# Who makes the low half of a split product: GpSimd from a second copy, or VectorE straight from PSUM

## The chip, the cores and the metric

One NeuronCore of a Trainium2 chip runs the whole program. The metric is the device time of one execution in microseconds (us). Engines are named as in the profile: PE is TensorE, DVE VectorE, ACT ScalarE, POOL GpSimd, SP the queue that issues most DMAs.

## The reference

```
x = x + segment_sum((layernorm(x) @ W)[dst] * edge_weight, src)   # x: 12500 x 256, 200000 edges
x = x + top1_moe_ffn(layernorm(x))                                # 8 experts, 256 -> 1024 -> 256, fp32
```

`layernorm(x) @ W` is called the support. The change touches only how the support is brought from PSUM to DRAM.

## The kernel before, in words

The program has three stages. The **front** (about the first 455 us) makes the support and sorts the edges into buckets. The **message stage** gathers support rows per edge, weights and sums them. The **routing and FFN stage** follows. PE, DVE, ACT, POOL and SP each run a program of their own, in an order written by hand, and meet at semaphores.

The front runs over 112 chunks of edges, in 7 sweeps of 16, each sweep two halves of 8 chunks (k = 0 to 7). In the shadow of 7 of the 8 chunks of a half one block of 128 rows of x is turned into support, 98 blocks in all. What follows is per chunk, k being its number in the half:

- PE (`sort_chunks`): the start matmuls (L1579, L1580), the product of the block before this one, `x_times_w` (L1596, four matmul passes in the trace, into PSUM bank 6), then in chunks 0 to 3 two `prefix` sums (L1548) for the next half, with the transpose of the present block (L1588, bank 5) between them, in chunk 4 `totals` (L1556), in chunk 6 `offsets` (L1561), in chunk 7 `steps` (L1566), then the row matmul (L1631, waits for DVE's `ridge`) and the reduction (L1639).
- DVE (`sort_chunks`): in chunks 0 to 3 two one-hots (L858), then `prod` (L945), `ridge` (L950), `zread` (L919, reads PE's reduction of the chunk before), and in chunks 4 to 7 small work for the next half: `bn_stats` (L967) in chunks 4 and 5, `count_rows` (L880 to L885) in 5, `place_buckets` (L891 to L899, needs `offsets`) in 6, `take_step` (L903) and the norm's scale in 7.
- ACT (`support`): in chunks 0 to 3 two evictions of prefix sums (L1330), the starts (L1365), the transposed block (L1392), then `store_block` (L1355, L1356) for the block before, then the normalisation of the next block (L1345).

A block's product P is stored as two halves, high and low: `sout[:, at, 0:D]` is P rounded to fp32r, `sout[:, at, D:2D]` is P minus that. ACT evicts P twice, rounded into `sout` (L1355) and whole into `swhole` (L1356), and then raises `s_high`. POOL waits for `s_high`, subtracts (L673, `support_low`) and raises `s_S`. The product of block n waits, by `since(pe, s_high, n)`, until block n - 1 has been read out of bank 6. SP stores seven blocks at a time once `s_S` has counted them. `swhole` has two slots, so ACT also waits on `s_S` for the block two before. Block numbers here are those within a half, 0 to 6: the product of block b stands in PE's chunk b + 1 (that of block 6 in chunk 0 of the next half). A time written X3 is the start of the product in chunk 3.

Of the kernel before, what the change touches and what calls it, by code (L numbers as in the profile page):

```python
# [5 lines left out]
def bass_gnn_then_top1_ffn(  # L6
# [16 lines left out]
    f32 = mybir.dt.float32  # L23
# [5 lines left out]
    ALU = mybir.AluOpType  # L29
    ACT = mybir.ActivationFunctionType  # L30
    AX = mybir.AxisListType

    P = 128
    N, D = x.shape
# [10 lines left out]
    BLOCKS = -(-N // P)  # L45
    LASTROWS = N - (BLOCKS - 1) * P
    GB = 7
# [30 lines left out]
    SWEEPS = CH // SWEEP  # L78
# [5 lines left out]
    BU = 2 * GB  # L84
# [26 lines left out]
    with ctx:  # L111
# [3 lines left out]
        def sem(name):  # L115
            return ctx.enter_context(nc.semaphore(name))
# [54 lines left out]
        def sb_in(stack, name, shape, dt=f32):  # L171
            return stack.enter_context(nc.sbuf_tensor(name, shape, dt))

        front_low = ExitStack()
# [2 lines left out]
        wR = sb_in(front_low, "wR", [P, TC, P])  # L177
        xin = sb_in(front_low, "xin", [P, 2 * GB, D])
        sout = sb_in(front_low, "sout", [P, 2 * GB, 2 * D], f32r)
        swhole = sb_in(front_low, "swhole", [P, 2, D])  # L180
        front_low.close()
        front_mid = ExitStack()
        tmp_f = sb_in(front_mid, "tmp_f", [P, TILES])
# [97 lines left out]
        ps = ctx.enter_context(nc.psum_tensor("ps", [P, 8, 512], f32))  # L281
# [51 lines left out]
        s_high = sem("s_high")  # L333
        s_S = sem("s_S")
# [22 lines left out]
        a_taken = sem("a_taken")  # L357
# [52 lines left out]
        def since(eng, semaphore, count):  # L410

            if isinstance(count, int) and count <= 0:
                return
            eng.wait_ge(semaphore, count)
# [20 lines left out]
        def turns(eng, n, body):  # L435

            body(0)
            with eng.Fori(1, n - 1) as it:
                body(it)
            body(n - 1)  # L440
# [175 lines left out]
        def _(pool):  # L616
# [47 lines left out]
            pool.tensor_copy(last_h[:, :], ident[:, P - 1:P]).then_inc(s_const, 1)  # L664


            def support_low(it):
                for h in range(2):
                    for j in range(GB):
                        n = it * BU + h * GB + j  # L670
                        pool.wait_ge(s_high, n + 1)
                        at = h * GB + j
                        pool.tensor_tensor(out=sout[:, at, D:2 * D], in0=swhole[:, at % 2, :], in1=sout[:, at, 0:D].bitcast(f32),  # L673
                                           op=ALU.subtract).then_inc(s_S, 1)
            turns(pool, SWEEPS, support_low)

            def add_rows(col, rows, done):

                pool.sem_inc(s_taken, 1)
                pool.indirect_dma_start(out=acc0, out_offset=bass.IndirectOffsetOnAxis(ap=col, axis=0),  # L680
                                        in_=rows, in_offset=None, compute_op=ALU.add).then_inc(done, 16)
# [111 lines left out]
        def _(dve):  # L793
# [128 lines left out]
            def place_rows(at):  # L922
                dve.wait_ge(b_row, at * HALF + HALF)
                nc.vector.tensor_tensor(place[:, bass.ds(at * HALF * PL, HALF * PL)], ps[:, 4, 0:HALF * PL],
                                        planeno[:, :, :].rearrange("p c r -> p (c r)"), ALU.add).then_inc(b_place, 1)

            def sort_chunks(it):
                head = isinstance(it, int) and it == 0
                last = isinstance(it, int) and it == SWEEPS - 1
                for i in range(SWEEP):  # L930
                    c = it * SWEEP + i
                    h, k = i // HALF, i % HALF
                    ahead = not (last and h == 1)
                    if ahead and k < HALF // 2:
                        for n in range(2 * k, 2 * k + 2):

                            one_hot(it * SWEEP + (h + 1) * HALF + n, (1 - h) * HALF + n, a_oh)
                    if k == 0 and not (head and i == 0):
                        place_rows(it * 2 + h - 1)

                    dve.wait_ge(m_off, it * 2 + h + 1)
                    dve.wait_ge(b_start, c + 1)

                    since(dve, b_red, c - 1)
                    nc.vector.tensor_tensor(ohb[:, i, :, :], ohb[:, i, :, :],  # L945
                                            start_h[:, i % 2, :].rearrange("p (a b) -> p a b", a=1).to_broadcast([P, CT, BLOCKS]),
                                            ALU.mult).then_inc(b_prod, 1)

                    since(dve, b_row, c - 1)
                    nc.vector.tensor_scalar(ridge[:, i % 2, :], iota_r[:, :], excl[:, bass.ds(c, 1)], None, ALU.is_ge).then_inc(b_ridge, 1)  # L950
                    if not (head and i == 0):
                        zread(c - 1, (i + 1) % 2)

                    if not ahead:
                        continue
                    g, o = it * 2 + h + 1, 1 - h
                    if k == 5:
                        count_rows(it * 2 + h + 1)
                    if k == 6:
                        place_buckets(it * 2 + h + 1)  # L960
                    if k == 4:
                        dve.wait_ge(s_xin[o], (it + (h + 1) // 2) * 16 + 16)
                        if last:
                            dve.wait_ge(s_xtail, 32)
                    if 4 <= k < 6:
                        for j in range(4 * k - 16, min(4 * k - 12, GB)):
                            nc.vector.bn_stats(stats[:, o, j, :], xin[:, o * GB + j, :])  # L967
                    if k == 5:
                        dve.drain()
                        for j in range(GB):  # L970
                            nc.vector.bn_aggr(mv[:, o, j, :], stats[:, o, j, :])
                        dve.drain()
                        nc.vector.tensor_scalar(ve[:, o, :], mv[:, o, :, 1], EPS, None, ALU.add).then_inc(s_var, 1)
                    if k == 7:
                        take_step(it * 2 + h + 1)
                        norm_scale(g, o)
            turns(dve, SWEEPS, sort_chunks)
            zread(CH - 1, (CH - 1) % 2)
            place_rows(CH // HALF - 1)


            link(nc.vector.tensor_scalar(tot[:, :], excl[:, :], float(CROWS), None, ALU.is_gt))
# [337 lines left out]
        def _(act):  # L1320
# [26 lines left out]
            def store_block(n, g2, h, j):  # L1347

                act.wait_ge(s_sp, n + 1)
                if j == 0:  # L1350
                    since(act, s_st[h], g2 * 16)

                since(act, s_S, n - 1)
                act.sem_inc(a_taken, 1)
                nc.scalar.activation(sout[:, h * GB + j, 0:D], ps[:, 6, 0:D], ACT.Copy)  # L1355
                nc.scalar.activation(swhole[:, (h * GB + j) % 2, :], ps[:, 6, 0:D], ACT.Copy).then_inc(s_high, 1)  # L1356

            normed(0, 0, 0, 0)

# [168 lines left out]
        def _(pe):  # L1528
# [62 lines left out]
            def x_times_w(n, r):  # L1591
                pe.wait_ge(s_xts, n + 1)

                since(pe, s_high, n)
                for k in range(KD):
                    done = nc.tensor.matmul(ps[:, 6, 0:D], xTs[:, r * KD + k, :], Ws[:, k, :], start=k == 0, stop=k == KD - 1)  # L1596
                done.then_inc(s_sp, 1)
# [257 lines left out]
```

## Time and profile before

| | |
|---|---|
| median of 3 runs | 2866.66 us (2864.19 to 2869.06) |
| the profiled execution | 2864.28 us, its span 2862.1 us |
| PE busy over the span | 2591.4 us, 91% |
| DVE busy | 2229.3 us, 78% |
| ACT busy | 1078.2 us, 38% |
| POOL busy | 1394.2 us, 49% |
| stretch 200 to 300 us (front) | PE 86.27, DVE 86.84, ACT 49.57, POOL 22.81 us busy; granted clock 0.97 |

The granted clock is TensorE's, as a share of full speed. The median of the runs lies 2.4 us above the profiled execution, and the profiled execution 2.2 us above its span.

### The profile page before, as it was taken

How to read it: one execution, taken by the hardware profiler on the slowest of the kernel's cores; microseconds unless marked ns; L12 is line 12 of the kernel's file. 1: busy time of each engine (PE TensorE's matmuls, PEld its weight loads, DVE VectorE, ACT ScalarE, POOL GpSimd, SP SyncE). 2: the span in 40 equal slices, each digit the busy share in tenths (PEclk: the TensorE clock that was granted, in tenths of full speed). 3: DMA queues.
4: the chain of work that ended last, by engine and by line, in shares of the span. 5: the costliest groups of instructions: out<-in, count | busy, mean ns of one | idle time of the engine just before them, and what ended most of it. 6: DMA issues, size and time to landing. Idle time of an engine off the chain costs nothing.

```text
span 2862.1 us, 61675 instructions
## 1 busy us (share of the span) xinstructions
PE 2591.4 (91%) x18983; PEld 2305.8 (81%) x18984; DVE 2229.3 (78%) x6085; ACT 1078.2 (38%) x2261; POOL 1394.2 (49%) x1365
## 2 busy tenths in 40 slices
PE   2888887999999999799999999999996999999996
PEld 2677776888888888688888888888895878878885
DVE  7888887888888888588888988888554677766675
ACT  0454554666666666300000000000263544554453
POOL 1122223666666666655555555555276243332333
PEclk7899998999999999899999999999855999999998
DMA  4478786999999999998888887888743131220221
GB/s 123 173 267 306 269 319 256 355 359 356 359 357 356 354 362 356 344 373 293 266 267 265 268 264 263 269 262 268 243 165 109 44 113 47 75 79 27 79 76 40
DMA packets 277508, 674.24 MB, mean 236 GB/s; under 512 B 44619, under 2 KB 112860, under 8 KB 277327
## 3 DMA queue, kind: packets, MB, share of 16 engines
q0 software_dynamic: 145920, 469.77, 46.3%
q1 hardware_dynamic: 131407, 202.33, 20.6%
q8 instruction: 80, 1.31, 0.2%
q14 instruction: 101, 0.83, 0.1%
HBM read 351.44 MB, written 376.23 MB: 254 GB/s over the span
## 4 chain that ended last, share of the span: by engine, by line
PE 75%; ACT 9%; DVE 8%; issue 4%; DMA 2%; DVEq 1%; POOL 1%; SPq 0%; ACTq 0%; POOLq 0%
PE ps L1712 30%; PE ps L1680 14%; PE ps L1816 8%; PE ps L1803 6%; ACT msg L1418 5%; PE ps L1669 4%; PE ps L1596 3%; PE ps L1548 3%; PE ps L1765 2%; PE ps L1658 2%; PE ps L1749 1%; ACT h L1500 1%; DMA fin_rows<-buf 1%; ACT hT L1506 1%; PE ps L1639 1%
## 5 line engine op out<-in xcount | busy, mean ns | idle before, releaser
L1712 PE MATMUL ps<-msg 128*128 128x256 f32 x3920 | 848.6, 380 | 15.8 <-DVE msg L1103 15.8
L1712 PEld LDWEIGHTS ps<-msg 128*128 128x128 f32 x3920 | 746.3, 190 | 117.9 <-DVE msg L1103 16.0
L710 POOL DMA_INDIRECT msg<-bounce,take_ring x490 | 489.6, 999 | 356.9 <-issue 353.7
L692 POOL DMA_INDIRECT bounce<-msg,put x448 | 483.9, 1080 | 243.7 <-issue 124.4
L1680 PE MATMUL ps<-win,oht 128*128 128x256 f32 x3584 | 543.5, 294 | 48.5 <-ACT msg L1418 48.5
L1418 ACT ACTIVATE msg<-ps 128x512 f32<-128x512 f32 x896 | 487.4, 596 | 239.2 <-PE ps L1680 239.2
L1103 DVE TENSOR_SCALAR msg<-iota,codes,msg 128x128 f32<-128x128 f32 x1960 | 551.2, 355 | 18.0
L1680 PEld LDWEIGHTS ps<-win,oht 128*128 128x128 f32 x3584 | 458.3, 190 | 94.1 <-ACT msg L1418 85.8
L1066 DVE TENSOR_SCALAR oht<-ps,iota_p 128x512 fp32r<-128x512 f32 x448 | 305.4, 744 | 118.5 <-PE ps L1669 117.5
L1324 ACT ACTIVATE sd<-ve 128x7 f32<-128x7 f32 x28 | 6.0, 214 | 883.0 <-DVE ve L811 883.0
L1816 PE MATMUL ps<-w2p,hT 128*128 128x256 f32 x2304 | 297.3, 288 | 14.1 <-DVE hT L1277 13.9
L1816 PEld LDWEIGHTS ps<-w2p,hT 128*128 128x128 f32 x2304 | 285.3, 195 | 23.4 <-DVE hT L1277 21.3
L1803 PE MATMUL ps<-fxT,w1p 128*128 128x512 f32 x1152 | 272.9, 397 | 15.1 <-issue 11.4
L784 POOL DMA_INDIRECT out_dram<-res,fidx x128 | 141.3, 1104 | 293.4 <-DVE res L1301 234.0
L1803 PEld LDWEIGHTS ps<-fxT,w1p 128*128 128x128 f32 x1152 | 219.3, 192 | 61.9 <-issue 12.1
L673 POOL TENSOR_TENSOR sout<-swhole,sout 128x256 fp32r<-128x256 f32 x98 | 84.7, 865 | 359.9 <-ACT swhole L1356 359.9
L1500 ACT ACTIVATE h<-ps,b1s 128x512 f32<-128x512 f32 x192 | 133.0, 692 | 265.2 <-PE ps L1803 210.4
L1277 DVE TENSOR_TENSOR hT<-h,hT 128x512 fp32r<-128x512 f32 x192 | 128.2, 692 | 115.0 <-ACT hT L1506 112.4
L1099 DVE TENSOR_SCALAR codes<-msg,used 128x4 f32<-128x4 f32 x490 | 121.9, 249 | 63.5 <-DMA msg<-bounce,take_ring 38.8
L1506 ACT ACTIVATE hT<-ps,b1s 128x512 fp32r<-128x512 f32 x192 | 132.9, 692 | 0.0
L759 POOL DMA_INDIRECT buf<-xr,slots x98 | 96.0, 980 | 70.6 <-DVE slots L1222 45.6
L1548 PEld LDWEIGHTS ps<-ohb,from_h 128*128 128x128 f16 x1568 | 84.2, 102 | 55.0 <-issue 25.6
(225 smaller groups left out, 3215.8 us busy)
## 6 DMA issues: line engine op xcount, KB each, us to landing
bounce<-zero SPq DMA_DIRECT2D x13, 3612.0 KB, 15.2
win<-support_dram SPq DMA_DIRECT2D x112, 256.0 KB, 6.0
support_dram<-sout SPq DMA_DIRECT2D x14, 1792.0 KB, 13.7
buf<-zero SPq DMA_DIRECT2D x13, 1280.0 KB, 18.0
fin_rows<-buf SPq DMA_DIRECT2D x32, 520.0 KB, 3.7
xin<-in_x_dram SPq DMA_DIRECT2D x13, 896.0 KB, 6.1
xr<-in_x_dram SPq DMA_DIRECT2D x13, 896.0 KB, 19.3
out_dram<-xr SPq DMA_DIRECT2D x13, 896.0 KB
```

Source lines behind the costliest of these rows:

```text
L692: pool.indirect_dma_start(out=bounce, out_offset=bass.IndirectOffsetOnAxis(ap=put[:, k, r:r + 1], axis=0), in_=msg[:, k * PL + r, :], in_o ...
L710: pool.indirect_dma_start(out=msg[:, slot, :], out_offset=None, in_=bounce, in_offset=bass.IndirectOffsetOnAxis(ap=take_ring[:, i // GB, i ...
L1066: nc.vector.tensor_scalar(oht[:, k % 2, q * K4:(q + 1) * K4, :].rearrange("p c m -> p (c m)"), ps[:, 1 + q, :], iota_p[:, 0:1], None, ALU. ...
L1103: done = nc.vector.tensor_scalar(oh2(slot)[:, k, :], iota_1[:, :], codes[:, i % 2, j, k:k + 1], msg[:, slot, K4 * D + K4 + k:K4 * D + K4 + ...
L1418: nc.scalar.activation(msg[:, k * PL + pair // 2, pair % 2 * 2 * D:(pair % 2 + 1) * 2 * D], ps[:, 5 + pair % 2, :], ACT.Copy).then_inc(g_m ...
L1500: nc.scalar.activation(h32[:, f % 4, :], ps[:, HB[f % 4], :], ACT.Relu, bias=b1s[:, bass.ds(e, 1), f])
L1506: nc.scalar.activation(hT[:, 0, f, :], ps[:, HB[f % 4], :], ACT.Relu, bias=b1s[:, bass.ds(e, 1), f]).then_inc(f_hs, 1)
L1548: done = nc.tensor.matmul(ps[:, 0, 0:BLOCKS], from_h[:, :], ohb[:, r, t, :], start=t == 0, stop=t == CT - 1)
L1680: done = nc.tensor.matmul(ps[:, 5 + pair % 2, i * D:(i + 1) * D], oht[:, k % 2, pair * 2 + i, :], win[:, k, part * D:(part + 1) * D], star ...
L1712: done = nc.tensor.matmul(ps[:, i % 2, 0:D], oh2(slot)[:, k, :], msg[:, slot, k * D:(k + 1) * D], start=j == 0 and k == 0, stop=j == BPL - ...
L1803: last = nc.tensor.matmul(ps[:, HB[f % 4], :], w1p[e][:, a, k, f * P:(f + 1) * P], fxT[:, b, k, :], start=k == 0 and a + b == 0, stop=k == ...
L1816: last = nc.tensor.matmul(ps[:, 5 + i // 2, i % 2 * D:(i % 2 + 1) * D], hT[:, a, f, i * P:(i + 1) * P], w2p[e][:, b, f, :], start=f == 0 a ...
```

## The change

The second eviction, its tile and POOL's subtraction are gone. DVE subtracts instead, with PSUM bank 6 as one input and the rounded half as the other. Each subtraction is written into DVE's own order, as the first instruction of a chunk: chunks 2 to 7 take blocks 0 to 5 of the half, and chunk 1 takes block 6 of the half before. The last block's follows the loop. The product of the next block now waits for the subtraction (`s_S`) instead of the eviction (`s_high`).

```
@@ -177,7 +177,6 @@
         wR = sb_in(front_low, "wR", [P, TC, P])
         xin = sb_in(front_low, "xin", [P, 2 * GB, D])
         sout = sb_in(front_low, "sout", [P, 2 * GB, 2 * D], f32r)
-        swhole = sb_in(front_low, "swhole", [P, 2, D])
         front_low.close()
         front_mid = ExitStack()
         tmp_f = sb_in(front_mid, "tmp_f", [P, TILES])
@@ -664,16 +663,6 @@
             pool.tensor_copy(last_h[:, :], ident[:, P - 1:P]).then_inc(s_const, 1)
 
 
-            def support_low(it):
-                for h in range(2):
-                    for j in range(GB):
-                        n = it * BU + h * GB + j
-                        pool.wait_ge(s_high, n + 1)
-                        at = h * GB + j
-                        pool.tensor_tensor(out=sout[:, at, D:2 * D], in0=swhole[:, at % 2, :], in1=sout[:, at, 0:D].bitcast(f32),
-                                           op=ALU.subtract).then_inc(s_S, 1)
-            turns(pool, SWEEPS, support_low)
-
             def add_rows(col, rows, done):
 
                 pool.sem_inc(s_taken, 1)
@@ -924,6 +913,10 @@
                 nc.vector.tensor_tensor(place[:, bass.ds(at * HALF * PL, HALF * PL)], ps[:, 4, 0:HALF * PL],
                                         planeno[:, :, :].rearrange("p c r -> p (c r)"), ALU.add).then_inc(b_place, 1)
 
+            def low_part(n, at):
+                dve.wait_ge(s_high, n + 1)
+                nc.vector.tensor_tensor(sout[:, at, D:2 * D], ps[:, 6, 0:D], sout[:, at, 0:D].bitcast(f32), ALU.subtract).then_inc(s_S, 1)
+
             def sort_chunks(it):
                 head = isinstance(it, int) and it == 0
                 last = isinstance(it, int) and it == SWEEPS - 1
@@ -931,6 +924,10 @@
                     c = it * SWEEP + i
                     h, k = i // HALF, i % HALF
                     ahead = not (last and h == 1)
+                    if k == 1 and not (head and h == 0):
+                        low_part(it * BU + h * GB - 1, (h * GB - 1) % BU)
+                    if k > 1:
+                        low_part(it * BU + h * GB + k - 2, h * GB + k - 2)
                     if ahead and k < HALF // 2:
                         for n in range(2 * k, 2 * k + 2):
 
@@ -977,6 +974,7 @@
             turns(dve, SWEEPS, sort_chunks)
             zread(CH - 1, (CH - 1) % 2)
             place_rows(CH // HALF - 1)
+            low_part(BLOCKS - 1, (BLOCKS - 1) % BU)
 
 
             link(nc.vector.tensor_scalar(tot[:, :], excl[:, :], float(CROWS), None, ALU.is_gt))
@@ -1349,11 +1347,7 @@
                 act.wait_ge(s_sp, n + 1)
                 if j == 0:
                     since(act, s_st[h], g2 * 16)
-
-                since(act, s_S, n - 1)
-                act.sem_inc(a_taken, 1)
-                nc.scalar.activation(sout[:, h * GB + j, 0:D], ps[:, 6, 0:D], ACT.Copy)
-                nc.scalar.activation(swhole[:, (h * GB + j) % 2, :], ps[:, 6, 0:D], ACT.Copy).then_inc(s_high, 1)
+                nc.scalar.activation(sout[:, h * GB + j, 0:D], ps[:, 6, 0:D], ACT.Copy).then_inc(s_high, 1)
 
             normed(0, 0, 0, 0)
 
@@ -1591,7 +1585,7 @@
             def x_times_w(n, r):
                 pe.wait_ge(s_xts, n + 1)
 
-                since(pe, s_high, n)
+                since(pe, s_S, n)
                 for k in range(KD):
                     done = nc.tensor.matmul(ps[:, 6, 0:D], xTs[:, r * KD + k, :], Ws[:, k, :], start=k == 0, stop=k == KD - 1)
                 done.then_inc(s_sp, 1)
```

DVE, first sweep, chunk 5 of the first half and the start of chunk 6. Before:

```order
L945 TENSOR_TENSOR ohb<-ohb,start_h 128x1372 [waits b_red,b_start,m_off]
L950 TENSOR_SCALAR ridge<-iota_r,excl 128x512 [waits b_row]
L919 TENSOR_REDUCE zsel<-ps 128x14 [waits b_red]
L880 TENSOR_SCALAR n_i<-tot 128x8 [waits a_totread]
L882 TENSOR_SCALAR n_i<-n_i 128x8 [waits m_up]
L884 CAST n<-n_i 128x8 [waits m_rows]
L885 CAST n_h<-n_i 128x8
L967 BN_STATS stats<-xin 128x6 x3
L971 BN_AGGR mv<-stats 128x2 x7
L973 TENSOR_SCALAR ve<-mv 128x7
L945 TENSOR_TENSOR ohb<-ohb,start_h 128x1372 [waits b_red,b_start,m_off]
```

and now (L942 is `prod`, L947 `ridge`, L908 `zread`, L869 to L874 `count_rows`, L918 the new subtraction):

```order
L918 TENSOR_TENSOR sout<-ps,sout 128x256 [waits s_high]
L942 TENSOR_TENSOR ohb<-ohb,start_h 128x1372 [waits b_red,b_start,m_off]
L947 TENSOR_SCALAR ridge<-iota_r,excl 128x512 [waits b_row]
L908 TENSOR_REDUCE zsel<-ps 128x14 [waits b_red]
L869 TENSOR_SCALAR n_i<-tot 128x8 [waits a_totread]
L871 TENSOR_SCALAR n_i<-n_i 128x8 [waits m_up]
L873 CAST n<-n_i 128x8 [waits m_rows]
L874 CAST n_h<-n_i 128x8
L964 BN_STATS stats<-xin 128x6 x3
L968 BN_AGGR mv<-stats 128x2 x7
L970 TENSOR_SCALAR ve<-mv 128x7
L918 TENSOR_TENSOR sout<-ps,sout 128x256 [waits s_high]
```

The subtraction stands ahead of `prod` in both chunks, each with a wait for ACT.

ACT, the same chunks 4 and 5 (L1334 and L1332 read the totals). Before:

```order
L1392 ACTIVATE xTs<-ps 128x256 [waits s_xt,s_sp]
L1334 ACTIVATE tot<-ps 98x8 [waits a_tot]
L1355 ACTIVATE sout<-ps 128x256 [waits s_sp,s_S]
L1356 ACTIVATE swhole<-ps 128x256
L1345 ACTIVATE xin<-xin,nmr,rs 128x256
L1365 ACTIVATE start_h<-ps 128x98 [waits b_z,b_prod]
L1392 ACTIVATE xTs<-ps 128x256 [waits s_xt,s_sp]
L1355 ACTIVATE sout<-ps 128x256 [waits s_sp,s_S]
L1356 ACTIVATE swhole<-ps 128x256
```

and now:

```order
L1386 ACTIVATE xTs<-ps 128x256 [waits s_xt,s_sp]
L1332 ACTIVATE tot<-ps 98x8 [waits a_tot]
L1350 ACTIVATE sout<-ps 128x256 [waits s_sp]
L1343 ACTIVATE xin<-xin,nmr,rs 128x256
L1359 ACTIVATE start_h<-ps 128x98 [waits b_z,b_prod]
L1386 ACTIVATE xTs<-ps 128x256 [waits s_xt,s_sp]
L1350 ACTIVATE sout<-ps 128x256 [waits s_sp]
```

The second eviction has gone, and with it ACT's wait on `s_S`.

PE, the start of a chunk with a product in it. Before:

```order
L1579 MATMUL ps<-upto,ident_h 128x98 [waits b_start]
L1580 MATMUL ps<-four_h,n_h 128x98
L1596 MATMUL ps<-Ws,xTs 128x256 [waits s_high,s_xts]
L1596 MATMUL ps<-Ws,xTs 128x256
L1548 MATMUL ps<-ohb,from_h 128x98 [waits a_upto,a_oh]
```

and now:

```order
L1573 MATMUL ps<-upto,ident_h 128x98 [waits b_start]
L1574 MATMUL ps<-four_h,n_h 128x98
L1590 MATMUL ps<-Ws,xTs 128x256 [waits s_S,s_xts]
L1590 MATMUL ps<-Ws,xTs 128x256
L1542 MATMUL ps<-ohb,from_h 128x98 [waits a_upto,a_oh]
```

Nothing moved; the product's wait changed from `s_high` to `s_S`.

## Rows read from the trace of the kernel before

**Rows 1.** Timeline, chunks 2 to 3 of a half: start us, duration us, engine, line
```profile
278.50 0.38 ACT L1355 ACTIVATE sout<-ps 128x256 fp32r<-128x256 f32 x1
278.78 0.38 ACT L1356 ACTIVATE swhole<-ps 128x256 f32<-128x256 f32 x1
...
279.30 1.10 PE L1596 MATMUL ps<-Ws,xTs 128*128 128x256 f32 x4 [0.17 <-ACT swhole L1356]
...
280.24 0.79 PE L1548 MATMUL ps<-ohb,from_h 128*128 128x98 f16 x14
...
280.77 1.64 DVE L858 TENSOR_TENSOR ohb<-iota_bh,key 128x1372 f16<-128x1372 f16 x2
...
281.46 0.79 PE L1548 MATMUL ps<-ohb,from_h 128*128 128x98 f16 x14 [0.20 <-ACT upto L1330]
...
283.24 1.10 PE L1596 MATMUL ps<-Ws,xTs 128*128 128x256 f32 x4
```

**Rows 2.** Timeline of the same half, chunk 4 to the next half's chunk 0
```profile
287.18 1.10 PE L1596 MATMUL ps<-Ws,xTs 128*128 128x256 f32 x4
287.37 1.40 DVE L967 BATCH_NORM_STATS2 stats<-xin 128x6 f32<-128x256 f32 x4
...
288.68 0.85 DVE L945 TENSOR_TENSOR ohb<-ohb,start_h 128x1372 f16<-128x1372 f16 x1
...
289.08 0.39 ACT L1355 ACTIVATE sout<-ps 128x256 fp32r<-128x256 f32 x1
...
290.01 0.56 DVE L880 TENSOR_SCALAR n_i<-tot  x1
...
292.43 1.10 PE L1596 MATMUL ps<-Ws,xTs 128*128 128x256 f32 x4 [0.38 <-ACT swhole L1356]
...
293.04 0.87 DVE L945 TENSOR_TENSOR ohb<-ohb,start_h 128x1372 f16<-128x1372 f16 x1
...
293.59 0.29 PE L1561 MATMUL ps<-n,before 128*128 x2
...
294.18 0.38 ACT L1355 ACTIVATE sout<-ps 128x256 fp32r<-128x256 f32 x1
...
295.05 0.60 DVE L899 TENSOR_TENSOR gap<-gap,excl  x1
...
295.58 0.86 DVE L945 TENSOR_TENSOR ohb<-ohb,start_h 128x1372 f16<-128x1372 f16 x1
...
296.83 0.27 PE L1631 MATMUL ps<-step_h,ridge 128*128 x4 [0.69 <-DVE ridge L950]
296.90 0.15 DVE L903 CAST step_h<-ps 128x8 f32 x1
...
297.82 1.12 PE L1596 MATMUL ps<-Ws,xTs 128*128 128x256 f32 x4
```

**Rows 3.** Costliest groups with shapes kept apart, DVE: busy us, mean ns
```profile
L1085 DVE TENSOR_TENSOR xr<-ps,xr 128x256 f32 x70 | 29.5, 421 | 38.8 <-PE ps L1712 38.8
```

**Rows 4.** Three DVE lines by source: minimum, median, maximum ns, first and last start
```profile
L950 DVE TENSOR_SCALAR ridge<-iota_r,excl x112: 340/347/890, 81.1 to 451.2; 128x512 f16<-128x512 f16 x112
...
L880 DVE TENSOR_SCALAR n_i<-tot x14: 172/558/564, 76.1 to 425.5; - x10, 128x8 int32<-128x8 f32 x4
...
L899 DVE TENSOR_TENSOR gap<-gap,excl x14: 166/599/720, 77.8 to 430.4; - x10, 128x8 f32<-128x8 f32 x4
```

**Rows 5.** One microsecond of an earlier half: busy of PE, PEld, DVE, ACT, POOL, clock
```profile
214.00:215.00 1.00, 0.25 (x6) 0.27 (x6) 1.00 (x5) 0.00 (x0) 0.00 (x0) 0.58 0.86 290
```

**Rows 6.** Timeline of PE: chunk 0's product, twelve halves apart
```profile
106.41 1.09 PE L1596 MATMUL ps<-Ws,xTs 128*128 128x256 f32 x4
...
433.41 2.04 PE L1596 MATMUL ps<-Ws,xTs 128*128 128x256 f32 x4
```

**Rows 7.** Timeline of the last half: two products in a row
```profile
442.19 1.10 PE L1596 MATMUL ps<-Ws,xTs 128*128 128x256 f32 x4 [0.38 <-ACT swhole L1356]
...
444.73 1.10 PE L1596 MATMUL ps<-Ws,xTs 128*128 128x256 f32 x4 [0.38 <-ACT swhole L1356]
```

More of the change, by code:

```diff
@@ L179, in bass_gnn_then_top1_ffn @@
         sout = sb_in(front_low, "sout", [P, 2 * GB, 2 * D], f32r)
-        swhole = sb_in(front_low, "swhole", [P, 2, D])
         front_low.close()
@@ L664, in _ @@
             pool.tensor_copy(last_h[:, :], ident[:, P - 1:P]).then_inc(s_const, 1)
[L667 to L675, printed above, removed]
             def add_rows(col, rows, done):
@@ L925, in place_rows, with low_part @@
                                         planeno[:, :, :].rearrange("p c r -> p (c r)"), ALU.add).then_inc(b_place, 1)
+            def low_part(n, at):
+                dve.wait_ge(s_high, n + 1)
+                nc.vector.tensor_tensor(sout[:, at, D:2 * D], ps[:, 6, 0:D], sout[:, at, 0:D].bitcast(f32), ALU.subtract).then_inc(s_S, 1)
             def sort_chunks(it):
@@ L933, in sort_chunks @@
                     ahead = not (last and h == 1)
+                    if k == 1 and not (head and h == 0):
+                        low_part(it * BU + h * GB - 1, (h * GB - 1) % BU)
+                    if k > 1:
+                        low_part(it * BU + h * GB + k - 2, h * GB + k - 2)
                     if ahead and k < HALF // 2:
@@ L979, in _ @@
             place_rows(CH // HALF - 1)
+            low_part(BLOCKS - 1, (BLOCKS - 1) % BU)
             link(nc.vector.tensor_scalar(tot[:, :], excl[:, :], float(CROWS), None, ALU.is_gt))
@@ L1351, in store_block @@
                     since(act, s_st[h], g2 * 16)
[L1353 to L1356, printed above, removed]
+                nc.scalar.activation(sout[:, h * GB + j, 0:D], ps[:, 6, 0:D], ACT.Copy).then_inc(s_high, 1)
             normed(0, 0, 0, 0)
@@ L1592, in x_times_w @@
                 pe.wait_ge(s_xts, n + 1)
-                since(pe, s_high, n)
+                since(pe, s_S, n)
                 for k in range(KD):
```

## The prediction

> **What bounds the kernel now.** I read the clock and span first, then busy time by stretch, then who waits for whom on PE, then the timeline of one half of a sweep. In the front PE and DVE are both busy about 87% of the time (86.27 and 86.84 of 100 us in the table above), so neither average says which one ends last. The timeline does, and it gives a different answer for the two parts of a half.
>
> In chunks 0 to 3 a ring through PE and ACT sets the pace. The product starts when ACT has ended the whole copy [rows 1]: the copy starts at 278.78 and lasts 0.38, so it ends at 279.16, and the product starts 0.14 later at 279.30. Then come the first prefix (280.24), the second prefix, which waits for an eviction of the first (281.46), and the two copies of the block. The next product starts at 283.24, so this chunk takes 3.94 us. DVE's two one-hots for the chunk began at 280.77. They last 1.64, and its other three instructions 1.32 (295.58 to 296.90 [rows 2]), so DVE has slack here and runs a chunk ahead.
>
> In chunks 4 to 7 DVE sets the pace. From the statistics at 287.37 to the step at 296.90 its instructions follow each other without an idle gap that the timeline shows, and the row matmul of chunk 7 waits 0.69 us for DVE's `ridge` [rows 2]. The product of chunk 0 follows 0.99 us behind that row matmul.
>
> **The change, part by part.** The work that leaves ACT and POOL is not on the path by itself. What counts is the order of three things: the eviction, DVE's subtraction, the next product.
>
> *Price of one subtraction.* The trace has the same shape, one input from PSUM and one from SBUF, 128x256: 421 ns [rows 3]. Instructions overlap their ends: four statistics of 256 elements last 1.40 us from start to end and the next instruction starts 1.31 us after the first [rows 2], so one occupies DVE for 0.33 us. I take 0.33 us of occupancy and 0.42 us until its result is seen. 98 of them are 32 us of DVE.
>
> *Chunks 1 to 4: the product.* Today: rounded copy ends at 278.88, whole copy at 279.16, product at 279.30 [rows 1]. After: rounded copy ends at 278.88, about 0.07 to DVE (an estimate from PE's 0.14 here and ACT's copies that overlap by 0.10), 0.42 for the subtraction, 0.14 to PE: product at 279.51. That is 0.21 more per chunk, the period 4.15. DVE is free in time: it has 0.33 + 1.64 + 1.32 = 3.29 us of work in 4.15. A second ring is not longer either: subtraction 0.33, one-hots 1.64, and from the second prefix to the rounded copy's end 1.36 (281.46 to 283.24, less the 0.42 from that copy to the product), 3.33 with some 0.15 of handoffs. Four such intervals, X0 to X4: +0.84 us per half.
>
> *Chunk 4.* Today DVE is ahead and starts the statistics at X4 + 0.19. Now its chunk 4 begins with the subtraction at X4 - 0.56, since it waits for ACT. With 0.33 + 1.32 behind it the statistics start at X4 + 1.09 and end their 1.31 at X4 + 2.40. Block 3's rounded copy ends at 289.08 + 0.39 = X4 + 2.29 [rows 2], so the subtraction of chunk 5 starts there too, and `prod` at X4 + 2.73 where today it is at X4 + 1.50: +1.23.
>
> *Chunk 5.* Today `prod` of chunk 6 is at X4 + 5.86. From POOL's going DVE gets back 0.39: `n_i` took 0.56 at 290.01 [rows 2], which is its median, and 0.17 where POOL was silent [rows 4]. So the subtraction of chunk 6 starts at 5.86 + 1.23 - 0.39 = X4 + 6.70. Here is the core of it: **the product of chunk 6 waits for this subtraction**, which stands behind all of DVE's work of chunk 5. It starts at 6.70 + 0.42 + 0.14 = X4 + 7.26, against 5.25 today (292.43). PE idles about 2 us before it.
>
> *Chunks 6 and 7.* `offsets` follows the product by 1.16 and takes 0.29, so DVE reads it at X4 + 8.75; DVE itself would be there at about 8.50, a wait of 0.25. `gap` gets back 0.43 (0.60 at 295.05, 0.17 without POOL [rows 2, 4]). DVE reaches chunk 7 at 8.40 + 1.23 - 0.39 + 0.33 - 0.43 + 0.25 = X4 + 9.39. The rounded copy of block 5 ends at the product + 2.13 (294.18 + 0.38 - 292.43) = X4 + 9.39, seen at 9.46. Then `prod` at 9.79 against 8.40: **+1.39**, and this goes to the row matmul of chunk 7 and to the next product.
>
> One half: 0.84 + 1.39 = 2.23 us. There are 13 halves with such work: 29.0 us. The last half has no prefixes or statistics; its products follow each other by 2.54 us, and each waits 0.38 for the whole copy [rows 7]. By the same exchange 7 intervals grow by 0.21: 1.5 us. At the end DVE waits about 1.4 us for the last eviction ahead of its closing work, but POOL no longer follows it and the store goes out sooner; I take +0.2. Sum: +30.7 us.
>
> *The clock.* After a stretch in which PE worked 0.25 of a microsecond the granted clock fell to 0.58 of full [rows 5], half speed and full being its two levels, 1.2 and 2.4 GHz. Products then take 2.04 us, not 1.10 [rows 6]. Twelve halves from 106.41 to 433.41 average 27.25 us [rows 6]; a half with no fall is 4 x 3.94 plus the 10.64 from 287.18 to 297.82 [rows 1, 2] = 26.40. So falls cost some 0.8 us per half now, on average: the product at 106.41 ran at full speed, that at 433.41 at half. The 2 us of idle ahead of the product of chunk 6 should bring one in every half. There the product (+0.94) and the offsets delay DVE's chunk 7 by 1.1, and the reduction and start matmuls at half speed add 0.5: 1.6 instead of 0.8. That is +0.8 x 13 = 10 us; bounds are 0 (no more falls than now) and 16 (only 0.4 of today's 0.8 goes away). I take 8. **Sum: +39 us** on 2864.28, so 2903; the median lies 2.4 us above that execution, of which I allow 1: 2904.
>
> **The rule that speaks for the change.** `ridge` takes 0.347 us in the median and up to 0.890; `n_i` 0.558 against 0.172 [rows 4]. The first `n_i` and `gap`, at 76.1 and 77.8, ahead of any subtraction on POOL, are the short ones. Relief on the path is 0.39 + 0.43 per half, 11 us in all, and it is in the sum above. The Trainium skill, "SBUF — State Buffer", section "Who interferes with whom", says that DVE and GpSimd share a pair of ports as an exclusive lock, so the second to issue waits out the first. These rows agree with that. By it alone, with the subtraction free, the kernel would come out faster.
>
> **Rivals.**
>
> *Relief wins (faster), 2855.* The port relief is worth 0.82 per half, 10.7 us, if the subtractions lie in DVE's idle time. It decides once four subtractions in chunks 4 to 7 cost less than 0.82 together, 0.2 us each. Against it: DVE has no idle time between 287.37 and 296.90 [rows 2], and the same shape takes 0.42. Chance 0.04.
>
> *Only occupancy, 2871.* If ACT's eviction always came before DVE asks, and PE's new wait hid behind other work, chunks 4 to 7 would cost 4 x 0.33 - 0.82 = 0.5 per half, +6.5 us. Against it: the product in chunks 1 to 4 starts right on ACT's copy today, with nothing else to wait for [rows 1]. Chance 0.10.
>
> *A second fall in every half, 2927.* If TensorE falls to half speed once in chunk 6 and again in chunks 0 to 3, where its own ring sets the pace, nothing there hides it. The product alone costs 0.94 more [rows 6], the prefixes behind it about as much again: 1.8 x 13 = 23 us more. For it: DVE and PE now wait in each other's turn in chunks 1 to 4 too. Against it: PE's waits in that ring are 0.17 and 0.20 of 3.94 us today [rows 1], and 0.21 more leaves it busy. Chance 0.12.
>
> *No change, 2867*: a term that I missed gives back what the waits cost. Chance 0.04.
>
> **How the numbers follow.** The forecast has 0.70, its own range 2885 to 2920 (clock term 0 to 16, handoffs off by 0.1 either way at the five waits of each half). The range runs 2880 to 2930: it takes in the third rival and leaves out the first two and the last, 0.18, and a little above. About 0.2% (5.7 us) is what a measurement can tell from no change. Slower by more has the forecast, the third rival and most of the second: 0.90; within 0.2%: 0.06; faster 0.04.
>
> **What the profile will show.** If right: the product's wait on ACT's copy turns into a larger one on DVE's subtraction, mostly in chunk 6. X4 to X6 grows from 5.25 to about 7.3. DVE idles on ACT's rounded copy some 0.7 to 1 us per chunk in chunks 1 to 4. `n_i` and `gap` fall to 0.17 to 0.2 us. The message stage starts 30 to 45 us later and keeps its own length. It would be wrong if the product of chunk 6 did not wait for DVE, if the subtraction cost clearly less than 0.33, or if the clock in the front stayed as it is or fell in most of a half.

## The result, and the profile after

| | before | changed |
|---|---|---|
| median of 5 runs | 2864.61 us | 2897.94 us (2896.43 to 2902.08) |
| ratio, 95% interval | 1 | 1.0118 (1.0107 to 1.0129) |
| profiled execution | 2864.28 us | 2902.08 us |

The change makes the kernel 33 us slower, 38 us in the profiled executions. The forecast was 2904, in a range of 2880 to 2930. One execution of e1 (3690.8 us) and one of e12 (2899.35 us), both at a visibly lower granted clock (0.643 and 0.890), are left out of the ratios below.

Where the time went is seen first from one line of the message stage, by source: least, median and greatest ns, then first and last start. Before:

```profile
L1680 PE MATMUL ps<-win,oht x3584: 274/282/562, 470.4 to 1180.0; 128*128 128x256 f32 x200
```

and in the changed kernel:

```profile
L1674 PE MATMUL ps<-win,oht x3584: 274/282/562, 505.7 to 1215.0; 128*128 128x256 f32 x200
```

The stage starts 35.3 us later and then takes the same 709 us. What comes after it took 3.1 us more in this execution, which no experiment explains. So the front carries nearly all of the loss. The row of busy times on the page of the changed kernel:

```profile
PE 2604.4 (90%) x18983; PEld 2317.4 (80%) x18984; DVE 2236.5 (77%) x6183; ACT 1051.1 (36%) x2163; POOL 1310.0 (45%) x1267
```

ACT lost 27 us of work and POOL 84. DVE gained only 7 for 98 more instructions, although those alone lasted 41: others of its instructions, which had been longer beside POOL's subtraction, became shorter (e3 and e4 below), and busy time counts ends that overlap only once. Fewer busy microseconds on ACT or POOL save no time by themselves. They count only where another engine had waited for that work.

The timeline of the changed kernel, chunks 3 and 4 of a half (start, duration, engine, line; in brackets the idle time before and what ended it), answers to [rows 1]:

```profile
299.64 0.38 ACT L1350 ACTIVATE sout<-ps 128x256 fp32r<-128x256 f32 x1
...
300.05 0.42 DVE L918 TENSOR_TENSOR sout<-ps,sout 128x256 fp32r<-128x256 f32 x1 [0.82 <-ACT sout L1350]
...
300.39 1.65 DVE L847 TENSOR_TENSOR ohb<-iota_bh,key 128x1372 f16<-128x1372 f16 x2
...
300.62 1.10 PE L1590 MATMUL ps<-Ws,xTs 128*128 128x256 f32 x4 [0.32 <-DVE sout L918]
...
303.77 0.38 ACT L1350 ACTIVATE sout<-ps 128x256 fp32r<-128x256 f32 x1
...
304.18 0.42 DVE L918 TENSOR_TENSOR sout<-ps,sout 128x256 fp32r<-128x256 f32 x1 [0.82 <-ACT sout L1350]
...
304.75 1.10 PE L1590 MATMUL ps<-Ws,xTs 128*128 128x256 f32 x4 [0.32 <-DVE sout L918]
```

The ring is the predicted one: rounded copy ended at 300.02, subtraction 0.03 later, product 0.15 after its end, then 4.13 us to the next product, where it was 3.94. DVE stands idle 0.82 us ahead of both of these subtractions. The same half from chunk 4 to chunk 7 answers to [rows 2]:

```profile
304.52 0.86 DVE L942 TENSOR_TENSOR ohb<-ohb,start_h 128x1372 f16<-128x1372 f16 x1
...
305.83 1.39 DVE L964 BATCH_NORM_STATS2 stats<-xin 128x6 f32<-128x256 f32 x4
...
306.60 0.38 ACT L1350 ACTIVATE sout<-ps 128x256 fp32r<-128x256 f32 x1
...
307.15 0.41 DVE L918 TENSOR_TENSOR sout<-ps,sout 128x256 fp32r<-128x256 f32 x1
...
307.47 0.86 DVE L942 TENSOR_TENSOR ohb<-ohb,start_h 128x1372 f16<-128x1372 f16 x1
...
308.79 0.16 DVE L869 TENSOR_SCALAR n_i<-tot  x1
...
311.39 0.42 DVE L918 TENSOR_TENSOR sout<-ps,sout 128x256 fp32r<-128x256 f32 x1
...
311.96 1.10 PE L1590 MATMUL ps<-Ws,xTs 128*128 128x256 f32 x4 [2.10 <-DVE sout L918]
...
313.12 0.29 PE L1555 MATMUL ps<-n,before 128*128 x2
...
313.53 0.17 DVE L882 COPY excl<-ps 128x8 f32 x1 [0.26 <-PE ps L1555]
...
313.71 0.38 ACT L1350 ACTIVATE sout<-ps 128x256 fp32r<-128x256 f32 x1
...
313.99 0.17 DVE L888 TENSOR_TENSOR gap<-gap,excl  x1
314.12 0.42 DVE L918 TENSOR_TENSOR sout<-ps,sout 128x256 fp32r<-128x256 f32 x1
...
314.46 0.86 DVE L942 TENSOR_TENSOR ohb<-ohb,start_h 128x1372 f16<-128x1372 f16 x1
...
315.72 0.26 PE L1625 MATMUL ps<-step_h,ridge 128*128 x4 [0.68 <-DVE ridge L947]
```

With X4 at 304.75: the statistics start at X4 + 1.08 (predicted 1.09, before 0.19), `prod` of chunk 5 at 2.72 (2.73, before 1.50), the subtraction of chunk 6 at 6.64 (6.70), the product of chunk 6 at 7.21 (7.26, before 5.25), with PE idle for 2.10 us ahead of it. DVE waits 0.26 for `offsets`. `prod` of chunk 7 is at 9.71 (9.79, before 8.40). The row matmul still waits for DVE's `ridge`. `n_i` takes 0.16 and `gap` 0.17 instead of 0.56 and 0.60.

The view by tile for `sout` adds the waits up, with the idle time of the engine and how often:

```profile
L918 DVE TENSOR_TENSOR sout<-ps,sout x98: 405/425/426, 88.2 to 488.1; 128x256 fp32r<-128x256 f32 x98
...
its engine sat idle before it (us, times) until:
  ACT sout L1350: 65.9, 59
  PE ps L1590: 3.4, 1
who waited for it (us, times):
  DVE sout L918: 65.9, 59
  PE ps L1590: 51.8, 82
```

Twelve halves, from chunk 0's product to the one twelve halves on, answer to [rows 6]:

```profile
109.15 2.04 PE L1590 MATMUL ps<-Ws,xTs 128*128 128x256 f32 x4
...
464.57 2.04 PE L1590 MATMUL ps<-Ws,xTs 128*128 128x256 f32 x4
```

They average 29.62 us, before 27.25: +2.37 a half, the falls of the clock included. By interval, as means over the twelve halves, in us:

| | X0-X1 | X1-X4, each | X4-X5 | X5-X6 | X6-X0 | half |
|---|---|---|---|---|---|---|
| before | 4.49 | 3.95 | 2.70 | 2.55 | 5.65 | 27.25 |
| changed | 5.00 | 4.13 | 2.95 | 4.23 | 5.06 | 29.62 |

X5 to X6 grows by 1.68 and X6 to X0 gives back 0.59: the product of chunk 6 waits, but what ends the half is DVE's chain.

The end of the front has a cost of its own. From the product of the last chunk 0 (433.41 before, 464.57 now) to the message stage it took 37.0 us before and takes 41.2 now. The last products of the changed kernel:

```profile
482.13 1.10 PE L1590 MATMUL ps<-Ws,xTs 128*128 128x256 f32 x4 [0.58 <-DVE sout L918]
...
484.29 0.42 DVE L918 TENSOR_TENSOR sout<-ps,sout 128x256 fp32r<-128x256 f32 x1 [1.00 <-ACT sout L1350]
...
485.81 0.30 PE L1625 MATMUL ps<-step_h,ridge 128*128 128x1 f16 x4 [1.61 <-DVE ridge L947]
...
486.60 1.04 PE L1590 MATMUL ps<-Ws,xTs 128*128 128x256 f32 x4
...
488.10 0.42 DVE L918 TENSOR_TENSOR sout<-ps,sout 128x256 fp32r<-128x256 f32 x1 [0.84 <-ACT sout L1350]
```

In the last chunk the subtraction stands ahead of `ridge` and waits for ACT, and PE's row matmul waits for `ridge`, so the last product comes 4.48 us behind the one before it, where it was 2.68. From there to the message stage it takes 19.15 us, where it was 17.86, as DVE's closing work stands behind one more wait for ACT.

### The profile page after: what moved, and what is told of

Same layout as the page of the kernel before. It is cut to its first block, busy times and chain, and to the rows that moved or that the text cites. A ratio compares the mean times of both kernels' runs of the same rounds, so it can differ in the third digit from the quotient of the medians.

```text
span 2900.2 us, 61458 instructions
## 1 busy us (share of the span) xinstructions
PE 2604.4 (90%) x18983; PEld 2317.4 (80%) x18984; DVE 2236.5 (77%) x6183; ACT 1051.1 (36%) x2163; POOL 1310.0 (45%) x1267
## 4 chain that ended last, share of the span: by engine, by line
PE 73%; DVE 9%; ACT 9%; issue 5%; DMA 2%; DVEq 1%; POOL 1%; SPq 0%; ACTq 0%; POOLq 0%
PE ps L1706 29%; PE ps L1674 14%; PE ps L1810 8%; PE ps L1797 6%; ACT msg L1412 5%; PE ps L1663 4%; PE ps L1590 3%; PE ps L1542 3%; PE ps L1759 2%; PE ps L1652 2%; PE ps L1743 1%; DMA fin_rows<-buf 1%; DVE sout L918 1%; ACT h L1494 1%; ACT hT L1500 1%
## 5 line engine op out<-in xcount | busy, mean ns | idle before, releaser
L1706 PEld LDWEIGHTS ps<-msg 128*128 128x128 f32 x3920 | 746.1, 190 | 117.9 <-DVE msg L1101 16.1
L1590 PE MATMUL ps<-Ws,xTs 128*128 128x256 f32 x392 | 116.8, 423 | 52.0 <-DVE sout L918 51.8
```

What stands on the lines that cost most here:

```text
L1706: done = nc.tensor.matmul(ps[:, i % 2, 0:D], oh2(slot)[:, k, :], msg[:, slot, k * D:(k + 1) * D], start=j == 0 and k == 0, stop=j == BPL - ...
```

## The experiments

All medians are set against runs of the kernel before on the same chip (2864.3 to 2865.9). "Front" is the start of the message stage in the profiled execution (470.4 before, 505.7 changed). "Half speed" counts the products, of 98, that took 1.74 to 2.05 us instead of 1.1. A fall is a stretch in which TensorE's granted clock is down to half; such a product marks one. 13 halves have a product in chunk 0, and in most runs all the slow ones are among these. In e5 four of the five are products of chunk 6, in e11 three of the seven are products of chunk 1 or 6, and e6 and e7 each count the very last product.

| run | median us | ratio, 95% interval | front | half speed |
|---|---|---|---|---|
| before | | 1 | 470.4 | 6 |
| changed | 2897.94 | 1.0118 (1.0107-1.0129) | 505.7 | 9 |
| e1 changed, two banks | 2888.82 | 1.0082 (1.0062-1.0102) | 494.2 | 13 |
| e2 before, two banks | 2857.89 | 0.9968 (0.9958-0.9979) | 463.8 | 10 |
| e3 before, small POOL subtraction | 2844.23 | 0.9930 (0.9913-0.9946) | 448.4 | 0 |
| e4 before, extra DVE instruction | 2871.94 | 1.0023 (1.0013-1.0032) | 476.4 | 7 |
| e5 changed, small subtraction | 2866.01 | 1.0001 (0.9991-1.0010) | 470.9 | 5 |
| e6 changed, early slot | 2890.88 | 1.0084 (1.0067-1.0101) | 495.8 | 7 |
| e7 changed, filler | 2884.58 | 1.0062 (1.0046-1.0079) | 488.7 | 1 |
| e8 two banks, late slot | 2853.17 | 0.9952 (0.9936-0.9969) | 468.0 | 9 |
| e9 e8 with filler | 2855.37 | 0.9971 (0.9959-0.9982) | 454.8 | 2 |
| e10 before, filler | 2869.28 | 1.0016 (1.0005-1.0028) | 464.4 | 3 |
| e11 changed, late slot | 2909.08 | 1.0162 (1.0145-1.0179) | 517.7 | 7 |
| e12 e8, one subtraction early | 2859.55 | 0.9974 (0.9963-0.9985) | 467.9 | 12 |

### Two banks: is it PE's wait? (e1, e2)

```
-    done = nc.tensor.transpose(ps[:, 5, ...], xin[:, j, ...])          # since(pe, s_xts, n)
+    done = nc.tensor.transpose(ps[:, 5 + j % 2, ...], xin[:, j, ...])  # since(pe, s_S, n - 1); e2: s_high
-    done = nc.tensor.matmul(ps[:, 6, 0:D], xTs..., Ws...)              # since(pe, s_S, n)
+    done = nc.tensor.matmul(ps[:, 5 + r, 0:D], xTs..., Ws...)          # that wait is gone
```

ACT's and DVE's reads follow the bank.

> The changed kernel, but block n is transposed into and multiplied in PSUM bank 5 + n%2. The product then waits for no earlier block; the wait for the subtraction of block n-2 moves to the transpose, 0.9 to 1.6 us later in PE's order. DVE's work and order stay as in the change. Theory (the product's wait on a subtraction queued behind DVE's work is the main cost): chunks 1 to 4 fall from 4.13 to about 3.75 us each, the product of chunk 6 starts about 1 us earlier; some 2.5 us per half, 13 halves, so 2866 us. Rival (DVE's 32 us of added work is the cost, whatever waits for it): within 5 us of the changed kernel's 2898.

> The kernel before, with the same two banks: the product no longer waits for the second eviction. Theory: today's chunks 1 to 4 are a ring through ACT's whole copy, so they go from 3.94 to about 3.75 us, and chunks 4 to 7, set by DVE, stay: 0.8 us per half, 10 us, 2855. Rival (PE and ACT work in parallel and the ring does not bind): 2864, no change.

e1 came 9 us below the changed kernel, not 32. Its timeline, from chunk 4 to chunk 7 of one half:

```profile
298.56 0.42 DVE L918 TENSOR_TENSOR sout<-ps,sout 128x256 fp32r<-128x256 f32 x1 [0.58 <-ACT sout L1350]
...
298.68 1.09 PE L1589 MATMUL ps<-Ws,xTs 128*128 128x256 f32 x4
...
303.98 1.09 PE L1589 MATMUL ps<-Ws,xTs 128*128 128x256 f32 x4
...
306.34 0.41 PE L1582 MATMUL ps<-ident,xin 128*128 128x128 f32 x2 [1.26 <-DVE sout L918]
...
309.82 0.27 PE L1624 MATMUL ps<-step_h,ridge 128*128 x4 [1.05 <-DVE ridge L947]
```

The product of chunk 4 starts 0.12 us after its subtraction begins and that of chunk 6 at X4 + 5.30, not 7.21: neither waits for DVE. The wait has moved to the transpose of chunk 6 (1.26 us), and `offsets` behind it still comes in time: DVE waits for nothing from that first subtraction to the row matmul of chunk 7. Yet the row matmul of chunk 7 is at X4 + 11.14, against 10.97 in the changed kernel, and it waits 1.05 us for `ridge`. From the subtraction at the head of chunk 4 to that row it is 11.26 us here and 11.54 there. What ended last was DVE's chain from that subtraction on; PE's 2.1 us stood beside it. The expectation, which took PE's wait in chunk 6 for the main cost, fell. The chunks at the ring's pace did shrink, to 3.90 us each. The 9 us understate what the bank gave, since e1 falls to half speed in all 13 halves and the changed kernel in 9. At some 2 us each (e7 below) four more falls hide 8 us, so the bank gave about 17 (an estimate). None of it lies in chunks 4 to 7: from X4 to the next X0, halves that end in a fall take 12.48 us in both kernels. In e2 the same edit gave 7 us, again with more falls (10 against 6), and its chunks 1 to 4 ran at 3.63 in the median: before the change ACT's whole copy did bind there.

### Relief from POOL, and occupancy alone (e3, e4)

e3 cuts POOL's subtraction to 4 columns and lets ACT write the whole copy where the low half belongs, so it leaves out the true low half. e4 adds to the kernel before:

```
+                if extra is not None:      # chunks 1 to 7
+                    nc.vector.tensor_tensor(junk[:, extra, :, :], ps[:, 2 + r:3 + r, 0:64].to_broadcast([P, 4, 64]),
+                                            zero[:, 0:D]..., ALU.subtract)
```

> The kernel before, with POOL's subtraction cut from 256 to 4 columns of each block (the low half keeps the whole product, so the output is not the reference's); ACT writes its whole copy there instead. Same waits, same orders. It prices the relief of DVE from POOL. Theory: 0.39 + 0.43 us per half on DVE's path in chunks 5 and 6, 11 us in all, 2854. Rival (relief is worth the sum of all lengthened DVE instructions, about 25 us): 2840. Rival (nothing on the path): 2864.

> The kernel before, plus one more DVE instruction in chunks 1 to 7 of every half, 128x256 fp32, one input from PSUM and one from SBUF as in the change, ahead of zread; nothing waits for its result and it waits for nothing new. POOL's subtraction stays. It prices the occupancy alone. Theory: hidden in chunks 1 to 3, on the path in 4 to 7: 4 x 0.33 = 1.3 us per half, 17 us, 2882. Rival (occupancy is the whole cost of the change, relief small): 2895 or more. Rival (hidden by DVE's idle time): 2866.

Both sizes missed. The relief is 21 us, twice what was expected: X6 to X0 fell from 5.65 to 4.54 us, and no product of chunk 0 ran at half speed. In the halves of the kernel before that end without a fall, X4 to X0 takes 10.67 us, in e3 9.80. So 0.87 a half, 11 us, is DVE's path, as expected, and the rest goes with the six falls that are gone, 12 us at some 2 us each. The extra instruction cost 6.6 us (6.0 by the profiled front), not 17. The rows of `n_i` say why the two do not add up. In e3, POOL all but silent:

```profile
L880 DVE TENSOR_SCALAR n_i<-tot x14: 159/160/172, 76.0 to 406.0; - x10, 128x8 int32<-128x8 f32 x4
```

and in e4, POOL as before the change:

```profile
L881 DVE TENSOR_SCALAR n_i<-tot x14: 155/159/171, 76.9 to 432.3; - x10, 128x8 int32<-128x8 f32 x4
```

In e4 `n_i` is short as well, 0.159 in the median where it was 0.558 [rows 4], although POOL still subtracts 256 columns. The extra instruction pushed it to the end of POOL's instruction. Before the change, each of the 13 long `n_i` starts some 0.5 us ahead of the end of a subtraction on POOL and ends 0.02 to 0.03 us behind that end (the one at 290.01 ends at 290.58, POOL's at 290.55). In e4 each starts only 0.06 to 0.07 us ahead of it. A stretch in which DVE stands blocked by POOL is room for other DVE work. The Trainium skill, "SBUF — State Buffer", section "Who interferes with whom", says that of DVE and GpSimd the one that issues first gets the ports they share for the whole instruction, while the other is fully blocked. The trace agrees: `n_i` lasted 0.558 us inside POOL's instruction and 0.159 at its end.

### The size of the subtraction (e5)

```
-  nc.vector.tensor_tensor(sout[:, at, D:2 * D], ps[:, 6, 0:D], sout[:, at, 0:D].bitcast(f32), ALU.subtract)
+  nc.vector.tensor_tensor(sout[:, at, D:D + 4], ps[:, 6, 0:4], sout[:, at, 0:4].bitcast(f32), ALU.subtract)
```

> The changed kernel with DVE's subtraction cut from 256 to 4 columns of each block (the rest of the low half is zero, so the output is not the reference's). Waits and order as in the change; only DVE's occupancy (0.33 to about 0.1 us) and latency (0.42 to about 0.16) shrink. Theory (ring in chunks 1 to 4, DVE's own chain from chunk 4 to 7): the period of chunks 1 to 4 falls from 4.13 to about 3.87, chunks 4 to 7 lose 4 x 0.25; 2.0 us per half, 26 us, 2871, still above the kernel before minus its relief. Rival (the cost is the waits' mere presence, not the size): 2893 or more. Rival (occupancy is all): below 2850.

Measured 2866, the period in chunks 1 to 4 3.86 as expected. So of the 33 us, 32 go with the size of the subtraction. Like e3, this kernel leaves out the true low half. With POOL silent as in e3, this kernel should stand near 2844 if waits cost nothing; it stands at 2866. Waits, order and DVE's lost lead thus cost some 22 us, the size 32, and the relief gives 21 back. This split is one of several: the size stretches the very waits it is separated from, and the falls changed too, with half-speed products down from 9 to 5 and four of these in chunk 6.

### PE's wait in chunk 6, and the clock (e6, e7)

e6 writes block 4's subtraction ahead of `bn_aggr` in chunk 5. e7 adds on PE:

```
+                    if ahead and k == 6:      # ahead of x_times_w
+                        for t in range(24):
+                            nc.tensor.matmul(ps[:, 0, 0:BLOCKS], ident_h[:, :], upto[:, i, :], start=True, stop=True)
```

> The changed kernel with block 4's subtraction written ahead of the aggregates of chunk 5 instead of at the start of chunk 6 (0.8 us earlier on DVE). The product of chunk 6 then waits about 1.3 us instead of 2.1. Prediction's reading (that wait is the core of the cost): 0.8 us per half, 10 us, 2888. Theory after the first runs (PE's wait there is hidden, because DVE's own chain ends last; only the 0.25 us that DVE waits for the offsets returns, and perhaps some clock): 3 us, 2895.

> The changed kernel with 24 matmuls of 128x98 fp16 into the idle prefix bank ahead of the product of chunk 6, where PE waits 2.1 us for DVE; they take some 1.4 us and nothing reads them. Theory of the clock: 9 of 13 products of chunk 0 ran at half speed, each costing about 1.3 us; if the idle ahead of chunk 6 brings the fall, the filler takes it away: 12 us, 2886. Rival (the idle in chunk 7, or nothing here, decides the fall): 2898, and the filler changes nothing.

e7 is 13 us below the changed kernel, with the same work and the same waits: every X4 to X6 is as before the edit (7.2), and all 13 products of chunk 0 run at full speed. The one slow product is the very last, which DVE's closing work waits for: from it to the message stage takes 20.25 us, 1.1 more than in the changed kernel. What these matmuls gave is clock. In the changed kernel the fall comes behind the long idle stretch ahead of the product of chunk 6, as the view by windows shows, microsecond by microsecond (busy of PE, its weight loads, DVE, ACT, POOL; granted clock; DMA):

```profile
310.00:311.00 1.00, 0.00 (x0) 0.00 (x0) 0.93 (x8) 0.46 (x2) 0.00 (x0) 1.00 0.00 0
311.00:312.00 1.00, 0.04 (x1) 0.07 (x1) 0.92 (x6) 0.00 (x0) 0.00 (x0) 1.00 0.00 0
312.00:313.00 1.00, 1.00 (x5) 0.85 (x6) 1.00 (x3) 0.00 (x0) 0.00 (x0) 1.00 0.00 0
313.00:314.00 1.00, 1.00 (x15) 0.96 (x13) 0.64 (x5) 0.57 (x3) 0.00 (x0) 0.81 0.00 0
314.00:315.00 1.00, 1.00 (x8) 0.92 (x5) 1.00 (x3) 0.34 (x3) 0.00 (x0) 0.50 0.56 44
315.00:316.00 1.00, 0.32 (x7) 0.30 (x7) 1.00 (x5) 0.09 (x1) 0.00 (x0) 0.50 0.51 37
```

0.50 of full is 1.2 GHz of 2.4. The product of chunk 6, at 311.96, still ran at 1.10 us; the reductions of chunks 6 and 7 and the product of chunk 0 paid. e7's front is 17.0 us shorter in spite of the 1.1 at its end, so the 9 falls cost some 2.0 us each. e6 gave 7 us (9.9 by its front), between the two expectations: X5 to X6 fell from 4.23 to 3.29 while X6 to X0 grew from 5.06 to 5.46. Three falls fewer in chunk 0, six against nine, are some 6 us of that. In halves that end without a fall, X4 to X0 went from 11.76 to 11.55 us, about the 0.26 that DVE had waited for `offsets`: nearly a microsecond less of waiting on PE was worth 0.2 on the path.

### The slot (e8, e11, e9, e12)

e8 is e1 with each subtraction behind `ridge`, and `offsets` ahead of the transpose on PE; e11 is the changed kernel, one bank, with the same slot and `offsets` where it was.

```
-                    if k > 1:
-                        low_part(it * BU + h * GB + k - 2, h * GB + k - 2)      # head of the chunk
...
                     nc.vector.tensor_scalar(ridge[:, i % 2, :], iota_r[:, :], excl[:, bass.ds(c, 1)], None, ALU.is_ge)
+                    if k > 1:
+                        low_part(it * BU + h * GB + k - 2, h * GB + k - 2)
```

> The two-bank form of the change, with each subtraction behind ridge instead of ahead of the chunk's work, and the offsets matmul ahead of the transpose on PE. Theory (DVE stands waiting for ACT at the start of chunks 1 to 4 and so enters chunk 4 with no work done ahead, 0.9 us per half, and the one-hots behind it hold the prefixes): the period of chunks 1 to 3 falls from 3.89 to about 3.65, chunk 4 to the next chunk 0 from 12.4 to about 10.8 to 11.3; 2 to 2.5 us per half below the two-bank form, 2858, at or below the kernel before. Rival (DVE is simply full in the front, so order does not matter): 2885.

> The changed kernel, one PSUM bank as there, with each subtraction behind ridge instead of ahead of the chunk's work. It tells the slot from the bank. Theory (the slot alone gives DVE its work done ahead, but the product of each chunk must then wait for a later instruction of DVE; in chunks 1 to 4 DVE is ahead and ACT still decides, so 4.13 stays, while chunk 4 to 0 shortens by 0.5 to 0.9): 2887. Rival (late slot and one bank lock PE behind DVE in every chunk): 2910 or more. Rival (the slot is nothing without the bank): 2898.

e8 runs at 2853, 12 us below the kernel before and 45 below the change, with all of the change's arithmetic in it. Its profiled execution is not a typical one: it took 2864.91 us at a mean clock of 0.934, the other three 2852.16 to 2853.20 at 0.940 or 0.941. So the rows of e8 show its order and its waits, but not the stretch where the other executions were faster. DVE's idle time ahead of the subtraction, 65.9 us over 59 waits in the changed kernel, is

```profile
its engine sat idle before it (us, times) until:
  ACT sout L1350: 8.1, 40
```

and chunks 1 to 4 run at 3.63 us in the median. In e11 the slot alone loses 11 us more: the product of chunk 1 waits for a subtraction that stands behind all of DVE's chunk 1, and X0 to X1 takes 5.6 to 6.6 us. So the late slot needs the second bank. How much of e8's gain is due to the early `offsets` was not tried by itself.

> The two-bank form with the late slot, plus 24 matmuls of 128x98 fp16 that nothing reads, ahead of the transpose of chunk 6, where PE waits 2.0 us for DVE's subtraction. In the profiled execution without them TensorE fell to half speed in every half and chunk 0 took 1.2 to 2.0 us longer. Theory (idle TensorE in chunks 6 and 7 brings the fall, also here): about 13 x 1.2 = 15 us less than the form without, 2838. Rival (DVE's chain hides what the clock costs here, as the times of the other executions suggest): 2853.

> The kernel before, plus 10 matmuls of 128x98 fp16 that nothing reads, ahead of the row matmul of chunk 7, where PE waits 0.69 us for DVE. The kernel before loses speed in about 6 of 13 halves. It splits what the cut of POOL's subtraction gave (21 us) into path and clock. Theory (about half of that was clock): the falls vanish and 6 x 1.3 = 8 us come back, 2857. Rival (all of it was DVE's path): 2865.

> The two-bank form with the late slot (2853), and block 4's subtraction moved from chunk 6 to chunk 5 ahead of the aggregates, so that PE's 2.0 us wait ahead of the transpose of chunk 6 goes away without any filler. DVE's instructions are the same. Theory (DVE's chain sets chunks 4 to 7, PE's wait only costs clock): the time from the product of chunk 6 to that of chunk 0 stays near 6 us, fewer half-speed products in chunk 0, 2845 to 2853. Rival (that wait was on the path in this form): 2 us per half, 2830. Rival (it moves the idle time to chunk 7 and the clock falls there): 2853.

In e10 the diff is that of e7 with 10 matmuls, in chunk 7 ahead of the row. The fillers of e9 and e10 did what they were to do in the front: half-speed products down to 2 and 3, the start of the message stage at 454.8 and 464.4, 13 and 6 us earlier. Their medians did not follow (2855 and 2869). In e10's profiled execution the time from the first layer of the FFN to the end was 658 us, in the kernel before 645, and the pause between the last matmul of the message stage and the first of the next stage, start to start, 17.6 instead of 16.1. e9 shows the same two signs (654 and 17.6), e7, with the same filler, hardly (646 and 16.5). Why a few matmuls more in the front lengthen a stage 1700 us later was not settled. e12 removed PE's wait ahead of the transpose without a filler, but 1.60 us of idle time came back ahead of the row matmul of chunk 6, which waits for `ridge`. The falls stayed in 12 halves, and e12 is no better than e8 (2859.55 against 2853.17). Its rival had the idle time move, though to chunk 7, and the clock fall all the same.

## Why the prediction was right or wrong

**Price and ring: right.** The subtraction took 0.425 us in the median (0.42 said) and the next DVE instruction started 0.34 us after it (0.33). The period was 4.13 (4.15), in the last half 2.74 (2.75), which answers to [rows 7], except for the last product.

**Chunks 4 to 7: right by size, wrong in emphasis.** In the half shown, every start of the working was met within 0.1 us. Over all halves without a fall, X4 to X0 grew by less than the 1.39 said: from 10.67 to 11.83 (e7), 1.16. But "here is the core of it", the product of chunk 6 waiting behind DVE's chunk 5, was not the cost. The wait came, 2.1 us in size, and e1 took it away from the product without shortening chunks 4 to 7 (12.48 us in halves that end in a fall, in both kernels). The cost on the path was what the same paragraphs counted without a bold word: DVE's chain starts with a wait for ACT and holds three more subtractions. The working had this; its commentary and e1's expectation did not.

**Relief: right on the path, short in all.** 0.39 + 0.43 per half was said, and 0.87 was found (e3). The nearness is in part luck. `gap` was long in only 8 of the 13 halves, 0.30 a half on average and not 0.43, and two lengthened instructions that the sum did not name, the `gap<-cumc` ahead of it and `ve`, made up the difference. Without POOL's subtraction the kernel gains 21, since the falls go too, all six of them. The rival that relief wins was wrong on price, not on mechanism; what refuted it is that the waits and the subtraction cost some 54 us.

**Only occupancy: refuted in size.** The trial with occupancy alone cost 6.6 us at 0.33 us x 4 per half of added work; the rival's +6.5 came from 17 less 11, so the numbers meet by another road: DVE's work filled time that it had spent blocked.

**The clock: wrong in place and number.** Said: a fall in every half, from the product of chunk 6 on, +8 us. Found: 9 falls against 6, each some 2 us, none in the product of chunk 6. So the clock took some 6 us. A second fall in every half did not happen.

**The sum: near, in part by luck.** Without falls, e7's front would start the message stage at 487.6 (488.7 less the 1.1 of its last product) and the kernel before at 458.4 (470.4 less six falls of 2.0; e10's 464.4 less three gives the same). These are estimates. The change without falls then costs 29 us, where the sum without the clock term was 30.7. But its parts are off in both directions. The 13 halves were to cost 29.0 and cost some 24 to 25, with chunks 4 to 7 at 1.16 and not 1.39 and the four intervals ahead of them at some 0.65 and not 0.84. The end of the front was to cost 1.7 and cost 4.2: the wait for ACT ahead of the last `ridge` (+1.8 us to the last product) was not seen, and the closing wait was 1.3 and not 0.2. The clock took 6 and not 8, and some 3 us outside the front were in no term.

The median grew by 33.3 and not by 37.8 since the profiled execution of the changed kernel was the slowest of its five.

## What to carry to other kernels

When a step moves from an idle engine to a busy one, list what stands behind it in the new engine's order and what it waits for: a subtraction that cost POOL nothing cost DVE its lead over ACT. Place such a step after the work that doesn't need it, and give its operand a second PSUM bank so that the late slot holds nobody up; here the slot alone lost 11 us and the bank alone gave 9, and both together, with `offsets` moved ahead of the transpose, turned +33 us into -12. A wait that grew is not yet a cost: ask, by taking it away, what ends last behind it.

## What was not expected of the hardware

- An instruction on 8 columns, `n_i`, took 0.56 us beside POOL's subtraction in 13 halves and 0.16 without it, and 0.16 again when one more DVE instruction pushed it to the end of POOL's (e4).
- 24 matmuls that nothing reads, 1.2 us in a stretch of 2.1 in which TensorE had been idle, made the kernel 13 us faster (e7).
